# Writing out the inner loop over pairs of groups in a gated cross-attention kernel

### Which function is being tuned?

```python
q = _ln(_fp8_linear_pertensor(ln_out, wq, wq_scale, q_in_scale).reshape(b, s, g, hpg, d), qln_w, qln_b)
k = _ln(_fp8_linear_pertensor(ln_out, wk, wk_scale, k_in_scale).reshape(b, s, g, d), kln_w, kln_b)
v = _fp8_linear_pertensor(ln_out, wv, wv_scale, v_in_scale).reshape(b, s, g, d)
core = _gqa(q, k, v).reshape(b, s, nh * d)
qx = _ln(_fp8_linear_pertensor(ln_out, wqx, wqx_scale, qx_in_scale).reshape(b, s, g, hpg, d), qxln_w, qxln_b)
kx, vx = jnp.split(jnp.einsum('bsi,oi->bso', cond, w_kv_x), 2, axis=-1)
kx = _ln(kx.reshape(b, sc, g, d), kxln_w, kxln_b)
xout = _gqa(qx, kx, vx.reshape(b, sc, g, d)).reshape(b, s, nh * d)
catq = _div_clamp_fp8(jnp.concatenate([core, xout], axis=-1), proj_smooth)
out = jnp.einsum('bsi,oi->bso', catq, wproj) * (proj_in_scale * proj_w_scale)
x = x + jnp.tanh(g_xattn[0]) * out
```

### What was edited?

Bodies 2 to 5 written out in place of the inner loop.

The same four bodies run in the same order in each row. Their group is now a constant; `parity` and `pair`, which were given for the loop, come from the group by the defaults and have the same values. The loop over rows stays, as does the separate last row.

```diff
         half = b * (ROW_JOBS // 2)
         engine.body(b, 1, Jobs(half, at))
-        with fori(0, 2) as i:
-            engine.body(b, i * 2 + 2, Jobs(half + i * every, at + every), parity=0, pair=i + 1)
-            engine.body(b, i * 2 + 3, Jobs(half + i * every, at + 2 * every), parity=1, pair=i + 1)
+        for g in range(2, 6):
+            engine.body(b, g, Jobs(half, at + (g - 1) * every))
         engine.body(b, 6, Jobs(half, at + 5 * every), phase_a=not last)
```

### Where does the old version spend its time?

The page is one execution under the profiler, slowest core; times in us unless marked ns, Lnnn a source line. Parts: engine busy times, 40 slices in busy tenths (PEclk is TensorE's granted clock), DMA queues, the critical chain, the costliest instruction groups (busy, mean ns, idle before and its releaser), DMA issues. The chain is left out here.

```text
span 3755.8 us, 83200 instructions
## 1 busy us (share of the span) xinstructions
PE 2982.4 (79%) x27075; PEld 2203.7 (59%) x27075; DVE 2933.3 (78%) x8509; ACT 2131.0 (57%) x4696; POOL 1314.2 (35%) x1445
## 2 busy tenths in 40 slices
PE   0578878788878878788878878787888878888677
PEld 0356656565656656565656656565656656666444
DVE  6688887888878887888878887888878887877523
ACT  0356655566656665566646655566656665666222
POOL 2133343334323343334423343334423343333222
PEclk9899989998999999998999999999989989998889
DMA  5000001000000001000000001000000000000512
GB/s 192 29 16 17 8 25 34 16 15 18 19 29 14 13 25 34 15 12 22 19 25 15 15 25 34 12 13 24 19 26 18 12 25 22 17 17 14 182 57 76
DMA packets 81320, 114.90 MB, mean 31 GB/s; under 512 B 7328, under 2 KB 67616, under 8 KB 80160
## 3 DMA queue, kind: packets, MB, share of 16 engines
q1 hardware_dynamic: 79392, 105.86, 8.9%
q0 software_dynamic: 1536, 4.20, 0.3%
HBM read 83.54 MB, written 26.49 MB: 29 GB/s over the span
## 5 line engine op out<-in xcount | busy, mean ns | idle before, releaser
L1112 POOL TENSOR_TENSOR p_lo<-p_f,p_hi 128x512 f16<-128x512 f32 x448 | 529.3, 1181 | 1619.0 <-ACT p_hi L748 1617.9
L639 PE MATMUL o_ps<-v_hi,p_hi 128*128 128x129 f16 (+1 forms) x3840 | 757.8, 231 | 4.9 <-DVE yo L985 3.7
L641 PE MATMUL o_ps<-v_hi,p_lo 128*128 128x129 f16 (+1 forms) x3840 | 756.0, 231 | 0.0
L640 PE MATMUL o_ps<-v_lo,p_hi 128*128 128x128 f16 (+1 forms) x3840 | 754.9, 230 | 0.0
L747 ACT ACTIVATE p_f<-score 128x512 f32<-128x512 f32 (+1 forms) x960 | 572.0, 596 | 201.0 <-PE score L620 184.7
L748 ACT ACTIVATE p_hi<-score 128x512 f16<-128x512 f32 (+1 forms) x960 | 577.0, 601 | 0.0
L903 DVE TENSOR_REDUCE mx<-work 128x1 f32<-128x802 f32 x512 | 488.8, 986 | 48.5 <-PE work L569 46.7
L549 PE MATMUL work<-wkv_hi,ctx_hi 128*128 128x256 f16 (+3 forms) x1664 | 458.2, 275 | 33.2 <-DVE v_lo L873 33.0
L549 PE MATMUL work<-wkv_lo,ctx_hi 128*128 128x256 f16 (+3 forms) x1664 | 456.1, 274 | 0.0
L549 PE MATMUL work<-wkv_hi,ctx_lo 128*128 128x256 f16 (+3 forms) x1664 | 455.7, 274 | 0.0
L639 PEld LDWEIGHTS o_ps<-v_hi,p_hi 128*128 128x128 f16 (+1 forms) x3840 | 398.7, 104 | 44.0 <-DVE yo L985 4.7
(11 more groups left out here) (256 smaller groups left out, 6669.3 us busy)
## 6 DMA issues: line engine op xcount, KB each, us to landing
smooth<-inv_smooth SPq DMA_DIRECT2D x64, 256.0 KB, 3.4
piece<-in_w_experts SPq DMA_DIRECT2D x64, 216.0 KB, 3.2
ctx_in<-in_ctxT SPq DMA_DIRECT2D x16, 800.5 KB, 4.8
w_split<-piece_hi SPq DMA_DIRECT2D x64, 108.0 KB, 2.6
w_split<-piece_lo SPq DMA_DIRECT2D x64, 108.0 KB, 3.0
w_stage<-in_w_self SPq DMA_DIRECT2D x8, 768.0 KB, 7.0
ew_hi<-w_split SPq DMA_DIRECT2D x1, 6048.0 KB, 26.4
ew_lo<-w_split SPq DMA_DIRECT2D x1, 6048.0 KB, 42.4
```

The costliest lines, as they stand in the source:

```text
L639: nc.tensor.matmul(o, ph, v_hi[0:r, ap, k, :], start=first and j in (0, 3), stop=False, skip_group_check=True)
L640: nc.tensor.matmul(o[:, 0:D], ph, v_lo[0:r, ap, k, :], start=False, stop=False, skip_group_check=True)
L641: last = nc.tensor.matmul(o, pl, v_hi[0:r, ap, k, :], start=False, stop=final, skip_group_check=True)
L1112: nc.gpsimd.tensor_tensor(p_lo[0:r, m % RING, :], p_f[0:r, m % RING, :], p_hi[0:r, m % RING, :], ALU.subtract).then_inc(plo_pool, 1)
```

### How long did it take before?

| | |
|---|---|
| median of 3 runs | 3754.91 us (3748.84 to 3758.67) |
| the profiled execution | 3757.57 us, span 3755.8 us |
| granted TensorE clock, mean | 0.925 |
| TensorE matmul busy | 2982.4 us, 79% |
| VectorE busy | 2933.3 us, 78% |
| ScalarE busy | 2131.0 us, 57% |
| GpSimd busy | 1314.2 us, 35% |
| instructions | 83200 |
| code moved by the two instruction queues | 3.26 MB and 1.58 MB |

### Faster or slower?

Run time stayed within half a per cent, down by 0.27%.

The kernel with the four bodies written out takes 3743.99 us (median of 9 runs, 3736.75 to 3748.10) against 3754.06 us (9 runs): a ratio of 0.9973, 95% interval 0.9963 to 0.9983. That is about 10 us, small but clear of the scatter. The profiled execution of after has a span of 3738.5 us, 17.3 us under that of before; they lie towards opposite ends of their kernels' scatter, so the two traces overstate the difference.

A forecast was written before the change was run, and what follows sets the result against it. The bound was taken to be the chain of small handovers between TensorE, ScalarE and VectorE, left unchanged. Jumps (2 us) and computed addresses (2.4 us), partly overlapping, were taken as 3 us saved: 3752 us, 8 in 10 between 3738 and 3764.

The forecast's parts named there:

- the size of the jump: Inner loop's jump back, body 3 to body 4: 0 to 0.5 us, 0.25 against the mean, 2 us in eight rows.
- cross-check: First score matmul's issue waits, 26.2 us: seven outer jumps at about 2.8 explain 20, so inner ones don't share the cost.
- The rival: Inner loop's second pass fetches no code; straight code stalls 4.7 us once per row, 3792 us; chance of slower 0.09.
- Computed addresses: Addresses computed from the inner counter: about 0.08 us a body, 2.4 us for 32 bodies, partly the jump's time.
- the seven other jumps: Inner loop's jumps back in rows other than the last: 0.25 us each, as for all eight rows.

### Why was the prediction right in its range and mis-sized in its sum?

The prediction was 3752 us (3738 to 3764) and no measurable change; measured were 3743.99 us, inside its range, and a gain of 10 us, clear of the scatter, where 3 were summed. That the time fell into the range is in part luck: the range was wide enough for a term that the sum didn't hold, and the ratio of 0.9973 lies just inside the 0.3% that was called no change.

**The main cause.** The part of the gain that the runs pin down comes from one of the fourteen jumps back that TensorE makes in these loops (eight inner, six of the row loop): that of the inner loop in the last row, from body 3 to body 4. There the second pass's code had to be fetched again; TensorE stood 3.00 us, then ran at a granted clock of 0.56 for 3.5 us, and the body behind it came 4.7 us late (7.73 us instead of 3.06 from VectorE's last reciprocal of one body to its first instruction of the next, called the edge). With that row alone written out the kernel took 3747.63 us, ratio 0.9983 (0.9974 to 0.9992): 6.5 of the 10 us, with an interval of 3.0 to 9.8, and 5.3 us in the last row by its trace.

**The step that failed** is the size of the jump. The prediction read one row's window, found 0 to 0.5 us, and multiplied by eight. For seven rows that holds: the edge falls from between 3.28 and 3.57 to between 3.12 and 3.13 us. The eighth row runs other code, the copy behind the row loop, and its jump was never looked at. The prediction's own cross-check came near to it. It explained the waits on issue of the first score matmul by seven jumps of the row loop, but seven passes make only six jumps back. TensorE's waits in the kernel before are

```profile
PE score L618 <- issue: 18.1, 6, 3.2
```

and the six add up as 2.78 + 2.88 + 3.20 + 3.15 + 3.11 + 3.00: five recorded jumps of the row loop, and the last row's inner one.

**Why that jump and not the others.** Not because of what the loop does, but because of where its code lies. In straight code TensorE's queue brings one packet for every 255 instructions or so (after: eight packets, 2,040 instructions between 3294 and 3410 us). One pass over TensorE's two bodies is 1,728 instructions in the trace, so 6.75 packets of 256 instructions, and the runs moved this code. In two runs no loop was written out, but 110 or 46 small matmuls stood ahead of TensorE's first work, where it idles; in a third, 200 waits on a semaphore long reached stood ahead of the last row's loop alone. Starts are parts of a packet, with the row loop of before as the zero; the differences follow from the instructions counted in the traces, to about 0.01. Edges are those behind body 3, packets those of the larger code queue from there to the end of body 5, in one row.

| loop | start | edge, us | packets |
|---|---|---|---|
| row loop, before | 0.00 | 3.28 to 3.57 | 0 |
| row loop, last row alone written out | 0.99 | 3.27 to 3.41 | 0 |
| row loop, code moved by 110 matmuls | 0.85 | 3.27 to 3.42 | 0 |
| row loop, code moved by 46 matmuls | 0.35 | 7.38 to 8.50 | 9 |
| last row, before | 0.54 | 7.73 | 9 |
| last row, 110 matmuls | 0.39 | 7.87 | 9 |
| last row, 46 matmuls | 0.90 | 3.15 | 0 |
| last row, row loop alone written out | 0.03 | 3.16 | 0 |
| last row, moved by 200 waits | 0.93 | 3.16 | 0 |

Starts of 0.85 to 1.03 (0.00 and 0.03 counted as 1.00 and 1.03) never stall and bring no packet, starts of 0.35 to 0.54 always do and bring nine. Moving all of the code by 46 matmuls, no loop touched, made all seven rows stall and took the kernel from 3754.13 to 3772.41 us. The table would fit a store of code that holds the loop when it touches seven packets and loses it at eight, but only if a packet begins 0.15 to 0.22 before the table's zero: with a border at the zero, a start of 0.85 would touch eight as well. The times of the packets point that way: ahead of the loops of before, the earliest of them begin when TensorE has reached 0.21 before that zero, counted in whole packets. No run tested the limits, and a first guess at them by this reading was wrong once. The Trainium skill ("Runtime: NRT & Kernel Launch", section "Instruction fetch mechanics") says that code streams in 16 KiB blocks, that TensorE's instruction store holds 128 KiB, and that a taken branch to a block not in its window stalls until a DMA has brought it; packets of 16.4 KB and the nine that come behind a stalling jump agree. Its sentence on a window of two blocks does not describe TensorE here: a jump back over 6.75 packets found its code in place.

**The rival held half.** The prediction feared that the second pass ran without fetching its code and that straight code would then stall once per row, for 3792 us. The first half is so: no packet of the larger code queue arrives during an ordinary row's second pass, and writing it out raises the fetch from 199 to 243 packets. The second is not: the seven packets that the straight code brings in a row's bodies 4 and 5 cause no stall, and a body takes 47.53 us.

**Computed addresses and the seven other jumps** were put at 0.08 us a body and 0.25 us a jump. Of the three body periods that belong to the loop's inside, the two without the jump shrink by 0.04 us each and the one with it by 0.13, in each of seven rows: 1.5 us in all. These terms were small, as forecast, and about twice too large.

**What stays open.** 10.1 us less the 6.5 of the last row leave 3.6 us for the row loop, with an uncertainty as large. The traces name 1.5 us of gain and 4.1 us of loss (six jumps of the row loop, 8.52 to 9.20 us each), so something else gave back about 6 us. Its place isn't shown. The periods that vary most are those of bodies 0, 1 and 6: within the trace of after, counted from VectorE's first instruction of a body, body 1 takes 57.4 to 59.8 us and body 6 takes 64.5 to 66.5 us, with the same code from row to row. In body 6 the granted clock goes with it (0.82 where it takes 66.5 us, 0.87 to 0.92 elsewhere); in body 1 it does so only in part (0.94 at 57.4 and at 58.8 us). Three traces with identical row-loop code (before, last row alone written out, last loop moved by waits) took 2955.1, 2951.9 and 2946.4 us for the first seven rows, the two with it written out 2947.0 and 2948.3. The means differ by 3.5 us, the like ones by up to 8.7. The very last body adds to the gap between the two profiled executions: it took 28.07 us in before and 25.24 in after, but 28.11 in the kernel with only the last row written out, so this isn't the straight code's doing alone. Whether the written-out code has a hand in these patterns wasn't tried.

### What carries over to other kernels?

Look at each copy of a loop's jump back, not at one: a jump costs next to nothing while the loop's code is still held (0.2 us a row here) and some 4 to 5 us when it has to be fetched again, and a hundred instructions anywhere ahead of it (46 matmuls with their weight loads) can change which. Count code-queue packets in the window of the jump: none in the second pass means that the loop is held; nine, with TensorE waiting on "issue" at the jump, meant here that it wasn't. Where a large loop body runs only twice, writing it out buys safety from that at its own jump; it does not buy the jump's price times the number of passes, and any edit that changes the length of TensorE's code can move the time of loops it doesn't touch by half a per cent.

### What did the runs show of the hardware that was not expected?

- The same 4 to 5 us stall can be switched on and off in loops that nobody edited: 46 matmuls in an idle stretch at the start cost 18.3 us in all.
- The row loop's own jump, always a refetch, also depends on where the code lies: edges of 7.29 and 7.39 us on average with the code moved, 8.52 before, 9.20 with the bodies written out.
- Part of the price of such a wait is TensorE's clock: 1.00 before 3.00 us of idle, 0.56 behind it. It does not always fall. In the last body of the last row TensorE waits 2.97 us in before and 2.98 in after for the same instruction of VectorE; the first score matmul behind it then took 0.63 us in before and 0.38 in after.
- 200 waits on a semaphore long reached are not free: TensorE stands 10.33 us on issue where they were put, about 52 ns for each, instead of 3.04 us for VectorE, and that body takes 6.6 us longer.
